# The address of every SBUF buffer in a two-layer graph network: large buffers first, on multiples of 2048 bytes

## The chip, the cores and the metric

The kernel runs on one NeuronCore of one Trainium2 chip. The metric is the device time of one execution in microseconds (us); the numbers given are the median of several executions and one profiled execution.

## What is computed

The reference is a residual block around a two-layer GraphSAGE network with 100000 nodes of 256 float32 features and 25000 edges, sorted by destination.

```python
def sage_conv(x, src, dst, W_l, b_l, W_r):
    agg = segment_sum(x[src], dst, num_segments=100000)
    deg = segment_sum(ones(25000), dst, num_segments=100000)
    return (agg / maximum(deg, 1))  @ W_l + b_l + x @ W_r

h = relu(sage_conv(x, src, dst, W1_l, b1, W1_r))
h = relu(sage_conv(h, src, dst, W2_l, b2, W2_r))
out = layernorm(x + h @ W3 + b3)            # rows of 256, eps 1e-5
```

All weights are 256 by 256. Products are float32: every operand is split into a high part in the type fp32r and a low part (the value less the high part), and three matmuls (high by high, high by low, low by high) stand for one.

## The kernel before

**Names.** P is 128 partitions, S is 4, G is 512 rows (a group), U is 4 groups (a pass), D is 256 features and K is 2 halves of the features. There are 196 groups of nodes, in 49 passes, and 49 tiles of 512 edges.

**First stage (about 35 to 2420 us).** Almost all nodes have no incoming edge, so every node is first computed as if it had none. For a group, SyncE loads 512 rows into `xn`; TensorE turns them round (`turn`, line 860); ScalarE and VectorE split the result into `xt_hi` and `xt_lo` (lines 489 and 654); TensorE multiplies by W1_r (`columns`, line 870: weights stationary, 512 columns of `xt` moving); ScalarE adds the bias, applies relu into `h_full` (line 496) and casts to `h_hi` (line 498); VectorE makes `h_lo` (line 658). The second layer is line 870 again with `h` moving, and the third is `by_rows` (line 881: 128 columns of `h` stationary, 256 columns of a weight moving). GpSimd adds the bias b3 to the input rows (`xb`, line 393), VectorE adds them to the product and takes the moments (lines 680, 692, 703), ScalarE normalises into `o` (line 509) and SyncE stores it. Each group so has 24 matmuls at line 870 and 24 at line 881, and 8 transposes. In the same passes the edges' first layer is made, one tile of edges a pass: GpSimd gathers source and destination rows into `xe` by indirect DMA (line 347), TensorE turns them, VectorE scans sums over equal destinations (`run`, `mean`, lines 732 and 738), TensorE multiplies (72 matmuls at line 881 a pass), and VectorE writes `src_h` and `dst_h` (lines 742 and 749), which SyncE stores to a table in HBM. The order on each engine is written out by hand, four groups deep, with semaphores.

**Last stage (about 2440 us to the end).** For each of 49 tiles of edges, GpSimd gathers the source rows from that table into `xn` (`fetch`, line 433: 4 indirect DMAs), SyncE loads the destination rows, the second layer is computed with the neighbours' mean and the third after it (24 matmuls at line 870 and 24 at line 881 a tile), and GpSimd scatters the finished rows from `o` to the output (`scatter`, line 444: 4 indirect DMAs). `o` has two buffers, so ScalarE (line 579) can write one only when the scatter of two tiles before has landed.

**Allocation (lines 61 to 107).** `sb(name, shape, dtype)` takes SBUF buffers one after the other, each behind the one before, rounded up to 32 bytes per partition. What stands ahead of the first is 16512 bytes per partition. The small buffers stand between the large ones, so that the start of every large buffer is set by what is ahead of it:

```python
        ident = sb("ident", [P, P])
        w_raw = sb("w_raw", [P, 5, K, D])
...
        eps = sb("eps", [P, 1])

        xn = sb("xn", [P, U, S, D])
...
        nb = sb("nb", [P, 2, S])

        xe = sb("xe", [P, 2, S, D])
```

Of the kernel before, what the change touches and what calls it, by code (L numbers as in the profile page):

```python
# [5 lines left out]
P = 128  # L6
S = 4
# [6 lines left out]
def build(nc, x, src, dst, W1_l, b1, W1_r, W2_l, b2, W2_r, W3, b3, out):  # L14
# [10 lines left out]
    f32, f32r, i32 = mybir.dt.float32, mybir.dt.float32r, mybir.dt.int32  # L25
    ALU, ACT = mybir.AluOpType, mybir.ActivationFunctionType
    N, D = x.shape
    E = src.shape[0]
    K = D // P
# [13 lines left out]
    with ExitStack() as ctx:  # L43
        def sb(name, shape, dt=f32):
            return ctx.enter_context(nc.sbuf_tensor(name, shape, dt))
# [12 lines left out]
        slot_tab = nc.dram_tensor("slot_tab", [N, 1], i32, kind="Internal").ap()  # L58
        seg_tab = nc.dram_tensor("seg_tab", [NE, 2, G], f32, kind="Internal").ap()

        ident = sb("ident", [P, P])
        w_raw = sb("w_raw", [P, 5, K, D])
        w_hi = sb("w_hi", [P, 5, K, D], f32r)
        w_lo = sb("w_lo", [P, 5, K, D], f32r)
        bias = sb("bias", [P, 2, K])
        b1_row = sb("b1_row", [P, D])
        b3_row = sb("b3_row", [P, D])
        b1_hi = sb("b1_hi", [P, K, 2], f32r)
        b1_lo = sb("b1_lo", [P, K, 2], f32r)
        bias_c = sb("bias_c", [P, K])  # L70
        eps = sb("eps", [P, 1])

        xn = sb("xn", [P, U, S, D])
        xb = sb("xb", [P, 2, S, D])
        xt_hi = sb("xt_hi", [P, 2, K, G], f32r)
# [3 lines left out]
        h_lo = sb("h_lo", [P, 3, K, G], f32r)  # L79
        y = sb("y", [P, 2, S, D])  # L80
        o = sb("o", [P, 2, S, D])
        stats = sb("stats", [P, S, 6])
        mv = sb("mv", [P, 2, S, 2])
        sd = sb("sd", [P, 2, S])
        rs = sb("rs", [P, 2, S])
        nb = sb("nb", [P, 2, S])

        xe = sb("xe", [P, 2, S, D])
        xe_hi = sb("xe_hi", [P, 2, K, G], f32r)
        xe_lo = sb("xe_lo", [P, 2, K, G], f32r)  # L90
# [6 lines left out]
        dst_h = sb("dst_h", [P, S, D])  # L97
        xdb = sb("xdb", [P, S, D])

        idx = sb("idx", [P, 3, NT], i32)  # L100
        own = sb("own", [P, NT], i32)
        base = sb("base", [P, NT], i32)
# [965 lines left out]
```

## Time and profile before

| | |
|---|---|
| median of 3 executions | 3079.15 us (3077.91 to 3080.98) |
| the profiled execution's own time | 3074.89 us |
| its span, first to last instruction | 3073.1 us |
| time around the span | 1.8 us |
| mean granted TensorE clock | 0.988 of full |

The page's engine line gives each engine's busy time as a share of the span. The views in stretches of time (first stage, last stage) tell which engine sets the pace in each; the order of instructions in time shows the distance from one matmul's start to the next, which is what a matmul costs a busy TensorE (the durations shown for single matmuls overlap). "Idle before" is the time that an engine stood still ahead of a group of instructions, with what ended it; "issue" is idle time that nothing in the profile explains. The granted clock is 1.00 at 2.4 GHz and 0.50 at 1.2 GHz.

### The profile page before, as it was taken

The numbers are of one execution on the slowest core, as the hardware profiler recorded it, in microseconds if no ns is written. First come the engines' busy times: TensorE is split into PE (matmuls) and PEld (weight loads), VectorE is DVE, ScalarE is ACT, GpSimd is POOL, SyncE is SP. The second block draws the span as 40 slices with busy tenths as digits, with TensorE's granted clock in tenths as the row PEclk, the third lists the DMA queues.
The fourth block names the chain that finished last, engine by engine and source line by source line (L and its number), as shares of the span: only waits on it lengthen the run. The fifth ranks groups of instructions, "written<-read, shape, count | busy, mean of one in ns | idle before, by whom it ended". The sixth has DMA issues, their size and how long they took to land. (4 is left out here: it accounts for less than half of the span.)

```text
span 3073.1 us, 56079 instructions
## 1 busy us (share of the span) xinstructions
PE 2906.6 (95%) x18457; PEld 2594.6 (84%) x18457; DVE 2441.1 (79%) x4001; ACT 1991.2 (65%) x2992; POOL 2157.1 (70%) x1830
## 2 busy tenths in 40 slices
PE   5999999999999999999999999999999898888885
PEld 4888888888888888888888888888888787777774
DVE  5888787878878788787887878778787797777775
ACT  4677676766767677676766767677676555454554
POOL 5777777767777677776767767676676467776766
PEclk9999999999999999999999999999999899999998
DMA  3444444444444444444444444444444465555553
GB/s 129 145 164 149 139 162 151 154 148 149 156 151 151 143 164 149 139 161 151 155 147 149 156 151 151 143 164 149 140 162 145 157 225 194 195 200 197 201 195 125
DMA packets 253118, 488.22 MB, mean 159 GB/s; under 512 B 37616, under 2 KB 165207, under 8 KB 253091
## 3 DMA queue, kind: packets, MB, share of 16 engines
q1 hardware_dynamic: 202498, 387.58, 37.2%
q0 software_dynamic: 50176, 99.91, 10.5%
q10 hardware_dynamic: 416, 0.40, 0.0%
q8 instruction: 14, 0.23, 0.0%
q14 instruction: 14, 0.11, 0.0%
HBM read 284.67 MB, written 206.22 MB: 160 GB/s over the span
## 5 line engine op out<-in xcount | busy, mean ns | idle before, releaser
L496 ACT ACTIVATE h_full<-pair,bias 128x512 f32<-128x512 f32 x784 | 532.1, 686 | 716.5 <-PE pair L870 696.4
L658 DVE TENSOR_TENSOR h_lo<-h_full,h_hi 128x1024 fp32r<-128x1024 f32 x392 | 645.8, 1647 | 196.8 <-ACT h_hi L498 171.0
L393 POOL TENSOR_TENSOR xb<-xn,b_row 128x1024 f32<-128x1024 f32 x196 | 470.5, 2401 | 312.5 <-DVE y L680 310.6
L347 POOL DMA_INDIRECT xe<-in_x_dram,e_stage x392 | 501.8, 1280 | 176.9 <-issue 97.4
L881 PE MATMUL pair<-w_hi,h_hi 128*128 128x256 f32 x1960 | 563.6, 288 | 20.9 <-DVE h_lo L658 19.0
L881 PE MATMUL pair<-w_hi,h_lo 128*128 128x256 f32 x1960 | 554.2, 283 | 0.0
L881 PE MATMUL pair<-w_lo,h_hi 128*128 128x256 f32 x1960 | 551.0, 281 | 0.0
L498 ACT CAST h_hi<-h_full 128x1024 fp32r<-128x1024 f32 x392 | 412.4, 1052 | 12.5
L870 PE MATMUL pair<-xt_hi,w_hi 128*128 128x512 f32 x980 | 406.0, 414 | 6.4 <-DVE xt_lo L654 4.3
L509 ACT ACTIVATE o<-y,nb,rs 128x256 f32<-128x256 f32 x784 | 407.0, 591 | 5.8 <-DVE nb L711 5.2
L881 PEld LDWEIGHTS pair<-w_hi,h_hi 128*128 128x128 f32 x1960 | 369.1, 188 | 41.6 <-DVE h_lo L658 31.5
L860 PE MATMUL pair<-ident,xn 128*128 128x128 f32 x2352 | 315.1, 283 | 88.0 <-DMA xn<-h_tab,c_stage 78.0
L870 PE MATMUL pair<-xt_lo,w_hi 128*128 128x512 f32 x980 | 389.6, 398 | 0.0
L870 PE MATMUL pair<-xt_hi,w_lo 128*128 128x512 f32 x980 | 388.0, 396 | 0.0
L860 PEld LDWEIGHTS pair<-ident,xn 128*128 128x128 f32 x2352 | 283.4, 146 | 121.9 <-issue 79.5
L881 PEld LDWEIGHTS pair<-w_lo,h_hi 128*128 128x128 f32 x1960 | 372.1, 190 | 2.1
L881 PEld LDWEIGHTS pair<-w_hi,h_lo 128*128 128x128 f32 x1960 | 367.8, 188 | 0.0
L680 DVE TENSOR_TENSOR y<-pair,xb 128x1024 f32<-128x1024 f32 x245 | 297.8, 1215 | 87.9 <-PE pair L881 87.9
L692 DVE BATCH_NORM_STATS2 stats<-y 128x6 f32<-128x256 f32 x980 | 344.1, 414 | 6.8
L870 PE MATMUL pair<-h_hi,w_hi 128*128 128x512 f32 x784 | 310.5, 396 | 0.0
L870 PE MATMUL pair<-h_lo,w_hi 128*128 128x512 f32 x784 | 309.8, 395 | 0.0
L870 PE MATMUL pair<-h_hi,w_lo 128*128 128x512 f32 x784 | 308.9, 394 | 0.0
(126 smaller groups left out, 6429.6 us busy)
## 6 DMA issues: line engine op xcount, KB each, us to landing
xn<-in_x_dram SPq DMA_DIRECT2D x196, 512.0 KB, 3.5
out_dram<-o SPq DMA_DIRECT2D x196, 512.0 KB
seg<-seg_tab SPq DMA_DIRECT2D x74, 512.0 KB
xdb_tab<-xdb SPq DMA_DIRECT2D x49, 512.0 KB
h_tab<-src_h SPq DMA_DIRECT2D x49, 512.0 KB
h_tab<-dst_h SPq DMA_DIRECT2D x49, 512.0 KB
xn<-h_tab SPq DMA_DIRECT2D x49, 512.0 KB
xb<-xdb_tab SPq DMA_DIRECT2D x49, 512.0 KB
```

What stands on the lines that cost most here:

```text
L347: nc.gpsimd.indirect_dma_start(out=xe[:, kind, s], out_offset=None, in_=x, in_offset=bass.IndirectOffsetOnAxis(ap=e_stage[:, kind, s:s + 1 ...
L393: nc.gpsimd.tensor_tensor(xb[:, b], xn[:, u], b3_row[:, :].unsqueeze(1).to_broadcast([P, S, D]), ALU.add).then_inc(xb_ok, 1)
L496: nc.scalar.activation(h_full[:, n, k], ps[:, k], ACT.Relu, bias=bias[:, n, k:k + 1]).then_inc(hf_ok[n], 1)
L498: nc.scalar.copy(h_hi[:, h], h_full[:, n]).then_inc(hhi_ok[n], 1)
L509: ins = nc.scalar.activation(o[:, b, s], y[:, b, s], ACT.Identity, bias=nb[:, b, s:s + 1], scale=rs[:, b, s:s + 1])
L658: nc.vector.tensor_tensor(h_lo[:, h], h_full[:, n], h_hi[:, h].bitcast(f32), ALU.subtract).then_inc(hlo_ok[n], 1)
L680: nc.vector.tensor_tensor(y[:, b].rearrange("p s d -> p (s d)"), ps[:, :, :].rearrange("p k g -> p (k g)"), xb[:, b].rearrange("p s d -> p ...
L692: ins = nc.vector.bn_stats(stats[:, s], y[:, b, s])
L860: ins = nc.tensor.transpose(ps[:, k, s * P:(s + 1) * P], rows_of[:, s, k * P:(k + 1) * P], ident[:, :])
L870: ins = nc.tensor.matmul(ps[:, m], wx[:, w, k, m * P:(m + 1) * P], a[:, k], start=first, stop=end)
L881: ins = nc.tensor.matmul(ps[:, s // 2, s % 2 * D:(s % 2 + 1) * D], a[:, k, s * P:(s + 1) * P], wx[:, w, k], start=first, stop=end)
```

## The change

Only the order of the allocations changes, and a buffer `pad` that nothing reads or writes is put ahead of them. The thirteen small buffers (`ident`, `bias`, `b1_row`, `b3_row`, `b1_hi`, `b1_lo`, `bias_c`, `eps`, `stats`, `mv`, `sd`, `rs`, `nb`) move behind the last large one, ahead of the small ones that stood there already. No instruction, wait, DMA or loop is touched: on all five queues the built program has the same instructions with the same waits in the same order, and differs in the addresses that they carry.

```diff
-        ident = sb("ident", [P, P])
+        pad = sb("pad", [P, 480])
         w_raw = sb("w_raw", [P, 5, K, D])
         w_hi = sb("w_hi", [P, 5, K, D], f32r)
         w_lo = sb("w_lo", [P, 5, K, D], f32r)
-        bias = sb("bias", [P, 2, K])
-        b1_row = sb("b1_row", [P, D])
...
-        eps = sb("eps", [P, 1])
-
         xn = sb("xn", [P, U, S, D])
...
         o = sb("o", [P, 2, S, D])
-        stats = sb("stats", [P, S, 6])
...
-        nb = sb("nb", [P, 2, S])
-
         xe = sb("xe", [P, 2, S, D])
...
         xdb = sb("xdb", [P, S, D])
 
+        ident = sb("ident", [P, P])
+        bias = sb("bias", [P, 2, K])
+        b1_row = sb("b1_row", [P, D])
...
+        nb = sb("nb", [P, 2, S])
         idx = sb("idx", [P, 3, NT], i32)
```

Start of each buffer in bytes per partition, as the built programs have them, and what is left over after the last multiple of 2048. Buffers of one row stand one behind the other without a gap, and each has a size that is a multiple of 2048.

| buffers | first start before | left over | first start after | left over |
|---|---|---|---|---|
| `w_raw`, `w_hi`, `w_lo` | 17024 | 640 | 18432 | 0 |
| `xn`, `xb`, `xt_hi`, `xt_lo`, `h_full`, `h_hi`, `h_lo`, `y`, `o` | 49952 | 800 | 49152 | 0 |
| `xe`, `xe_hi`, `xe_lo`, `seg`, `run`, `mean`, `mean_hi`, `mean_lo`, `src_h`, `dst_h`, `xdb` | 140320 | 1056 | 139264 | 0 |
| `ident` | 16512 | 128 | 196608 | 0 |
| `b1_row` | 47776 | 672 | 197152 | 544 |
| `b3_row` | 48800 | 1696 | 198176 | 1568 |
| `idx` | 197664 | 1056 | 199584 | 928 |

All starts, before and after, are multiples of 32. Before, the weights' and `ident`'s are multiples of 128 as well, and those of the other two large groups lie 32 past a multiple of 64.

## Rows read from the trace of the kernel before

**Rows 1.** Page, part 1: busy us, share of the span, instructions.
```profile
PE 2906.6 (95%) x18457; PEld 2594.6 (84%) x18457; DVE 2441.1 (79%) x4001; ACT 1991.2 (65%) x2992; POOL 2157.1 (70%) x1830
```

**Rows 2.** Engines' busy us by stretch: first stage, then last stage.
```profile
core 0: us, PE busy (x) PEld busy (x) DVE busy (x) ACT busy (x) POOL busy (x), PEclk, DMA share, GB/s
100.00:2390.00 2290.00, 2274.08 (x14724) 2040.05 (x14723) 1861.78 (x3025) 1605.86 (x2410) 1640.95 (x1275) 1.00 0.46 151
...
2470.00:3050.00 580.00, 495.70 (x2929) 433.94 (x2927) 459.72 (x787) 299.74 (x464) 407.63 (x446) 0.97 0.58 197
```

**Rows 3.** TensorE in order of time, first stage: start us, duration us, instruction.
```profile
1200.30 0.29 PE L881 MATMUL pair<-w_hi,h_hi 128*128 128x256 f32 x1
...
1203.18 0.39 PE L870 MATMUL pair<-h_hi,w_hi 128*128 128x512 f32 x1
...
1205.97 1.03 PE L860 MATMUL pair<-ident,xn 128*128 128x128 f32 x8
...
1207.08 0.40 PE L870 MATMUL pair<-xt_hi,w_lo 128*128 128x512 f32 x1
...
1209.65 1.03 PE L860 MATMUL pair<-ident,xe 128*128 128x128 f32 x8
```

**Rows 4.** The same view, between the stages, at the lower clock.
```profile
2419.59 0.41 PE L881 MATMUL pair<-w_hi,h_lo 128*128 128x256 f32 x1
...
2421.08 0.41 PE L881 MATMUL pair<-w_hi,h_hi 128*128 128x256 f32 x1
```

**Rows 5.** Stretch view of the lower clock.
```profile
2420.50:2421.20 0.70, 0.70 (x5) 0.70 (x5) 0.00 (x0) 0.00 (x0) 0.38 (x1) 0.50 0.88 263
```

**Rows 6.** Groups by line: shapes, count | busy us, mean ns | idle before, releaser.
```profile
L658 DVE TENSOR_TENSOR h_lo<-h_full,h_hi 128x1024 fp32r<-128x1024 f32 x392 | 645.8, 1647 | 196.8 <-ACT h_hi L498 171.0 <-issue 25.7
...
L807 DVE TENSOR_TENSOR h_lo<-h_full,h_hi 128x1024 fp32r<-128x1024 f32 x49 | 60.0, 1225 | 12.4 <-ACT h_hi L568 6.9 <-issue 2.1
...
L803 DVE TENSOR_TENSOR xt_lo<-mean,xt_hi 128x1024 fp32r<-128x1024 f32 x49 | 59.7, 1218 | 103.3 <-ACT xt_hi L558 84.5 <-issue 18.8
...
L745 DVE TENSOR_TENSOR mean_lo<-mean,mean_hi 128x1024 fp32r<-128x1024 f32 x49 | 59.5, 1215 | 0.0
```

**Rows 7.** The same view, ScalarE's casts of 1024 columns.
```profile
L498 ACT CAST h_hi<-h_full 128x1024 fp32r<-128x1024 f32 x392 | 412.4, 1052 | 12.5
...
L522 ACT CAST mean_hi<-mean 128x1024 fp32r<-128x1024 f32 x49 | 51.3, 1047 | 0.0
L558 ACT CAST xt_hi<-mean 128x1024 fp32r<-128x1024 f32 x49 | 51.1, 1042 | 30.8 <-DVE mean L793 24.3 <-issue 6.5
```

**Rows 8.** The same view, GpSimd's additions of 1024 columns.
```profile
L393 POOL TENSOR_TENSOR xb<-xn,b_row 128x1024 f32<-128x1024 f32 x196 | 470.5, 2401 | 312.5 <-DVE y L680 310.6
...
L400 POOL TENSOR_TENSOR xdb<-xe,b_row 128x1024 f32<-128x1024 f32 x49 | 118.1, 2410 | 0.0
```

**Rows 9.** Groups by line in the last stage, 2470 to 3050 us.
```profile
L444 POOL DMA_INDIRECT out_dram<-o,c_stage x186 | 206.0, 1107 | 92.4 <-issue 85.3 <-ACT o L579 6.2 <-PE pair L860 0.9
L433 POOL DMA_INDIRECT xn<-h_tab,c_stage x171 | 180.8, 1058 | 80.1 <-issue 57.2 <-POOL c_stage L430 22.9
```

**Rows 10.** Waits in the last stage: waiter, released by, us in total, times, longest.
```profile
ACT o L579 <- DMA out_dram<-o,c_stage: 152.9, 37, 8.0
...
PE pair L860 <- DMA xn<-h_tab,c_stage: 75.8, 35, 4.2
```

**Rows 11.** Waits in the first stage, 200 to 2300 us.
```profile
PEld pair L881 <- DVE h_lo L658: 25.3, 45, 0.6
...
PE pair L881 <- DVE h_lo L658: 14.6, 44, 0.3
```

More of the change, by code:

```diff
@@ L64, in build @@
         w_lo = sb("w_lo", [P, 5, K, D], f32r)
-        bias = sb("bias", [P, 2, K])
-        b1_row = sb("b1_row", [P, D])
[L67 to L70, printed above, removed]
-        eps = sb("eps", [P, 1])
         xn = sb("xn", [P, U, S, D])
@@ L81, in build @@
         o = sb("o", [P, 2, S, D])
-        stats = sb("stats", [P, S, 6])
-        mv = sb("mv", [P, 2, S, 2])
-        sd = sb("sd", [P, 2, S])
-        rs = sb("rs", [P, 2, S])
-        nb = sb("nb", [P, 2, S])
         xe = sb("xe", [P, 2, S, D])
@@ L98, in build @@
         xdb = sb("xdb", [P, S, D])
+        ident = sb("ident", [P, P])
+        bias = sb("bias", [P, 2, K])
+        b1_row = sb("b1_row", [P, D])
+        b3_row = sb("b3_row", [P, D])
+        b1_hi = sb("b1_hi", [P, K, 2], f32r)
+        b1_lo = sb("b1_lo", [P, K, 2], f32r)
+        bias_c = sb("bias_c", [P, K])
+        eps = sb("eps", [P, 1])
+        stats = sb("stats", [P, S, 6])
+        mv = sb("mv", [P, 2, S, 2])
+        sd = sb("sd", [P, 2, S])
+        rs = sb("rs", [P, 2, S])
+        nb = sb("nb", [P, 2, S])
         idx = sb("idx", [P, 3, NT], i32)
```

## The prediction

> **What bounds the kernel now.** I began with the engines' busy time over the whole span [rows 1]: TensorE is busy 95% of it, the next engine, VectorE, 79%. That is a mean over two unlike stages, so the next view is the one by stretch [rows 2]. In the first stage TensorE is busy 2274.08 of 2290 us, 99.3%, at the full granted clock. Nothing that another engine or a DMA gains can shorten this stage by more than the 16 us that TensorE is idle in it; a change of what a matmul costs goes into the time in full. In the last stage no engine is full: TensorE is busy 495.70 of 580 us, and its clock is 0.97. There the groups by line answer: GpSimd's busy time, 407.63 us [rows 2], and the idle time ahead of its two kinds of indirect DMA, 92.4 and 80.1 us [rows 9], make 580.1 us, so GpSimd is at work on its queue all the time. Of that idle time only 6.2 and 0.9 us wait for another engine; the rest is "issue" and GpSimd's own small copies. ScalarE waits 152.9 us for scatters to land and TensorE 75.8 us for gathered rows [rows 10], which looks like a stage bound by DMA; but with GpSimd's queue full, an earlier landing would only let them wait for GpSimd's next instruction instead.
>
> So two prices decide: a matmul in the first stage, and an indirect DMA's time on GpSimd in the last.
>
> **The change, part by part.** No instruction is added, removed or moved, on no queue, so there is no step to count: every term is a number of instructions times what the new address takes from or adds to one of them.
>
> *TensorE.* The order of instructions in time gives the price [rows 3]: 24 matmuls of 256 columns start from 1200.30 to 1203.18 us, 0.1200 us each; 12 of 512 columns from 1203.18 to 1205.97, 0.2325 us each; 11 more, with `xt` moving, from 1207.08 to 1209.65, 0.2336 us each. What the columns alone would take is seen where the clock was 0.50 [rows 5]: 7 matmuls of 256 in 1.49 us [rows 4], 0.2129 us each, half of which is 0.1064 at full clock, and 0.2129 for 512 columns. So a matmul of 256 has 0.0136 us over its columns and one of 512 has 0.0196. If the addresses cause this, the change could take it away. The first stage has 196 × 24 = 4704 matmuls of 512 and 196 × 24 + 49 × 72 = 8232 of 256, so all of the excess is 92 + 112 = 204 us.
>
> I take none of it, because the two kinds already differ in alignment. At line 881 the moving operand is a weight, which starts at a multiple of 128 bytes already; at line 870 it is `xt` or `h`, 32 past a multiple of 64. Per column the aligned one has the larger excess: 0.0136/256 against 0.0196/512, 53 against 38 millionths of a us. The stationary operand is the other way round (aligned at line 870, not at 881), so a cost on that side is not excluded by this pair; it stays in the range.
>
> The other end is a loss: operands that now all start at the same place may meet. The nearest row is the spread that equal matmuls show among themselves, 0.2336 less 0.2325, 0.0011 us; on all 12936 matmuls of the stage that is 14 us. I take nothing, since the buffers that meet (`xt`, `h_full`, `h_hi`, `h_lo`, `xb`, `y`, `o`) already share one remainder, 800, and keep their distances from each other; only weights against these, and these against the edges' buffers, change.
>
> *VectorE, ScalarE, GpSimd.* Here the trace holds a test, since buffers with the remainders 800 and 1056 do the same work. VectorE's subtraction of 1024 columns takes 1225 ns with all operands at 800 (line 807), 1218 mixed (803), 1215 with all at 1056 (745) [rows 6]. ScalarE's cast takes 1052, 1047 and 1042 [rows 7]; GpSimd's addition 2401 and 2410 [rows 8]. These are differences of 1%, on engines that hide under TensorE. The same subtraction takes 1647 ns at line 658 with the same buffers as at 807: what runs beside it matters, the address less. What this could cost or give the end is bounded by TensorE's waits for it, 25.3 + 14.6 = 40 us in 2100 us [rows 11]; I take 0, as nothing beside it changes.
>
> What these rows say of addresses can be set against a rule. The Trainium skill, "SBUF — State Buffer", section "Door 1: The DMA port swizzle", says that SBUF is read in lines of 16 bytes and that crossing into a new one costs; by that, starts at multiples of 32 are as good as starts at multiples of 2048, and the sum is 0. The rows by remainder agree with it, though none has a remainder of 0.
>
> *DMA.* Stage one has its DMA engines at a share of 0.46, the last stage at 0.58 [rows 2]; no transfer sets the pace of either. If every SBUF access of a DMA became cheaper, the last stage could give back the 7.1 us in which GpSimd waits for others [rows 9], no more; if dearer, the same cover (GpSimd's full queue) hides it at first. I take 0.
>
> *The small buffers.* Their remainders change by other amounts, but they are read in operations that hide under the engines above; `pad` is never touched. 0.
>
> **The sum.** 3074.9 us for the profiled execution, plus 0. The median of the runs shown is 4.3 us above that execution (0.14%), with 3 us between the fastest and the slowest, so I forecast the median of before, **3079 us**. About 0.2%, 6.2 us, is what a measurement of this kernel can tell from no change.
>
> **Rivals.**
>
> *A, matmuls become cheaper (faster).* If what a matmul of 512 has more than one of 256 (0.0196 − 0.0136 = 0.0060 us) is the price of its moving operand's start, 4704 × 0.0060 = 28 us go: 3051. If all of the excess on both operands goes, 204 us: 2875. For it: TensorE is the bound, and something holds it above its columns at full clock that is not there at half clock. Against it: the aligned weights as moving operand, above. Chance 0.15, of which 0.05 for more than 34 us.
> The Trainium skill, "TensorE: Matmul & The Clock Gate", section "Back-to-back issue gap", gives 518 cycles for 512 columns, that is 216 ns; the rows show 232 to 234 ns here, and by its figure an estimate of 4704 × 17 ns, 80 us, could go if the address were the reason.
>
> *B, operands meet (slower).* All large buffers now start at one remainder, so a matmul's two reads, weight and activation, walk through SBUF in step, beside the writes of ScalarE and VectorE to buffers of the same remainder. Its place is lines 870 and 881 in the first stage, its price the spread that equal matmuls already show, 0.0011 us: 12936 × 0.0011 = 14 us, 3093. It decides from 0.0005 us a matmul on (6.2 us / 12936). For it: this spread exists at equal clock and shape, so something beside a matmul does touch it, and there is no idle time to hide it. Against it: `h`, `xt` and `xe` reads show no more than that with different remainders. Chance 0.20, of which 0.08 for more than 17 us.
>
> *C, DMAs become cheaper (faster, a little).* Gathers, scatters and stores touch SBUF at starts 32 past a multiple of 64 now. The place is the last stage; the gain is GpSimd's 7.1 us of waits: 3072. For it: the waits for landing in rows 10 are long. Against it: GpSimd's own issue fills the stage. Chance 0.13.
> The Trainium skill, "DMA: Bandwidth & Descriptors", section "How a descriptor splits into AXI transactions", says that a descriptor which does not start at a multiple of 256 bytes begins at the boundary below and fetches bytes that it does not use; a row of 1 KB that starts 32 past one would take 5 transactions in place of 4, and now 4. No row of before shows a transfer at a multiple of 256 to compare.
>
> **How the numbers follow.** No measurable change 0.52, A 0.15, B 0.20, C 0.13. Faster by over 0.2% is A and C, 0.28; slower is B, 0.20; within is 0.52. The forecast alone would reach from 3073 to 3085. The range takes in A's smaller price, 3051, with some of the unknown on the stationary side, down to 3045, and B's 14 us with a little more, up to 3096. Left out are A's larger gains, 0.05, and B's larger losses, 0.08.
>
> **What the profile after would show.** Right: distances of 0.120 and 0.233 us in the same places, subtractions, casts and additions within 1% of the rows, TensorE again 99% busy in the first stage and GpSimd's busy and idle time again the whole of the last. A shows as 0.227 us or less at line 870 (or less than 0.119 at 881), B as distances longer by 0.0005 us or more with the same clock, C as unchanged distances with the last stage shorter. The forecast is wrong in its reason, even with the time unchanged, if gains in one stage pay for losses in the other.

## The result and the profile after

The changed kernel takes 3063.76 us (median of 5 executions, 3061.99 to 3064.64) against 3078.21 us for the kernel before on the same chip (5 executions, 3075.53 to 3080.98): a ratio of 0.9952, with a 95% interval of 0.9937 to 0.9966. That is 14 us less, beyond the 0.2% that can be told from no change. Its profiled execution has a span of 3061.0 us, 12.1 less than that of before. The forecast was no measurable change, so its likeliest case did not come; rival A, cheaper matmuls, did, in part.

Line numbers of the changed kernel are one lower: line 869 is 870 of before, 880 is 881, 657 is 658. First the page's engine line, which answers to [rows 1].

```profile
PE 2895.9 (95%) x18457; PEld 2602.3 (85%) x18457; DVE 2444.5 (80%) x4001; ACT 1996.3 (65%) x2992; POOL 2163.2 (71%) x1830
```

The engines' busy time by stretch, as in [rows 2]: TensorE still is at work nearly all of the first stage, with 55 more matmul records in the same 2290 us, and idle for 5.7 us more of it. In the last stage the work of a stretch is about the same (its first 512-column matmul comes 10 us earlier than before, so the same 580 us reach nearer to its end).

```profile
100.00:2390.00 2290.00, 2268.38 (x14779) 2045.50 (x14778) 1873.09 (x3038) 1617.27 (x2420) 1653.59 (x1277) 1.00 0.46 151
2470.00:3050.00 580.00, 488.81 (x2860) 433.76 (x2858) 451.52 (x779) 294.75 (x458) 407.17 (x447) 0.94 0.55 194
```

TensorE in order of time, at the place of the program that [rows 3] show.

```profile
1194.73 0.28 PE L880 MATMUL pair<-w_hi,h_hi 128*128 128x256 f32 x1
...
1197.25 0.40 PE L869 MATMUL pair<-h_hi,w_hi 128*128 128x512 f32 x1
...
1200.00 1.03 PE L859 MATMUL pair<-ident,xn 128*128 128x128 f32 x8
...
1201.11 0.40 PE L869 MATMUL pair<-xt_hi,w_lo 128*128 128x512 f32 x1
...
1203.62 1.04 PE L859 MATMUL pair<-ident,xe 128*128 128x128 f32 x8
```

21 matmuls of 256 columns take 2.52 us, 0.1200 each, as before. 12 of 512 columns take 2.75 us, 0.2292 each in place of 0.2325, and 11 more 2.51 us, 0.2282 in place of 0.2336. Over the whole first stage the mean distance from one 512-column matmul to the next is 228.8 ns against 233.7, and most are at 226 or 227.

So 4.9 ns a matmul were gained, 84 times a pass, 407 ns of the 48.52 us of a pass. A pass became only 180 ns shorter (48.34 us). Adding up the distances between all starts of TensorE's instructions in a pass, by kind, shows where the rest went: the two places where line 880 follows the transposes of edges became 214 ns longer together (986 against 772 ns). These are waits for `h_lo` on VectorE, which answer to [rows 11]. A weight load (PEld) and the matmul behind it wait for the same `h_lo` at the same time, so the two rows are not to be added up; the distances between starts count each wait once.

```profile
PEld pair L880 <- DVE h_lo L657: 40.1, 87, 0.8
...
PE pair L880 <- DVE h_lo L657: 19.7, 44, 0.5
```

The other engines' prices are the old ones: subtraction 1661 ns (1647), cast 1051 (1052), GpSimd's addition 2400 (2401) [rows 6 to 8].

```profile
L657 DVE TENSOR_TENSOR h_lo<-h_full,h_hi 128x1024 fp32r<-128x1024 f32 x392 | 651.1, 1661 | 187.8 <-ACT h_hi L497 187.7
L392 POOL TENSOR_TENSOR xb<-xn,b_row 128x1024 f32<-128x1024 f32 x196 | 470.4, 2400 | 297.4 <-DVE y L679 295.4
...
L497 ACT CAST h_hi<-h_full 128x1024 fp32r<-128x1024 f32 x392 | 412.0, 1051 | 12.5
```

The last stage, as in [rows 9, 10]: GpSimd's 407.17 us busy and the idle time ahead of its DMAs, 94.2 and 79.1 us, make 580.5 of 580 us. Its queue is still what paces this stage, which from its first to its last 512-column matmul on `xe` takes 600.7 us against 602.4.

```profile
L443 POOL DMA_INDIRECT out_dram<-o,c_stage x190 | 213.3, 1123 | 94.2 <-issue 71.9 <-ACT o L578 17.5 <-POOL c_stage L438 3.9
L432 POOL DMA_INDIRECT xn<-h_tab,c_stage x168 | 174.4, 1038 | 79.1 <-issue 43.6 <-POOL c_stage L429 35.6
```

From the first 512-column matmul to the last of the first stage it is 2373.6 us against 2382.6. So of 12.1 us of the span 9.0 come from the first stage, 1.7 from the last, and the rest from its two ends and the stretch between the stages. The medians differ by 14.4 us, so some 5 us of the gain lie outside the first stage.

### The profile page after: what moved, and what is told of

It is laid out like the page before. It is cut to its first block and busy times, and to the rows that moved or that the text cites. A ratio compares the mean times of both kernels' runs of the same rounds, so it can differ in the third digit from the quotient of the medians.

```text
span 3061.0 us, 56079 instructions
## 1 busy us (share of the span) xinstructions
PE 2895.9 (95%) x18457; PEld 2602.3 (85%) x18457; DVE 2444.5 (80%) x4001; ACT 1996.3 (65%) x2992; POOL 2163.2 (71%) x1830
## 5 line engine op out<-in xcount | busy, mean ns | idle before, releaser
L657 DVE TENSOR_TENSOR h_lo<-h_full,h_hi 128x1024 fp32r<-128x1024 f32 x392 | 651.1, 1661 | 187.8 <-ACT h_hi L497 187.7
L880 PEld LDWEIGHTS pair<-w_hi,h_hi 128*128 128x128 f32 x1960 | 376.8, 192 | 51.7 <-DVE h_lo L657 47.7
L497 ACT CAST h_hi<-h_full 128x1024 fp32r<-128x1024 f32 x392 | 412.0, 1051 | 12.5
L859 PE MATMUL pair<-ident,xn 128*128 128x128 f32 x2352 | 322.9, 288 | 86.6 <-DMA xn<-h_tab,c_stage 76.9
L859 PEld LDWEIGHTS pair<-ident,xn 128*128 128x128 f32 x2352 | 290.3, 148 | 120.3 <-issue 77.5
L880 PEld LDWEIGHTS pair<-w_hi,h_lo 128*128 128x128 f32 x1960 | 377.2, 192 | 0.0
```

What stands on the lines that cost most here:

```text
L497: nc.scalar.copy(h_hi[:, h], h_full[:, n]).then_inc(hhi_ok[n], 1)
L657: nc.vector.tensor_tensor(h_lo[:, h], h_full[:, n], h_hi[:, h].bitcast(f32), ALU.subtract).then_inc(hlo_ok[n], 1)
L859: ins = nc.tensor.transpose(ps[:, k, s * P:(s + 1) * P], rows_of[:, s, k * P:(k + 1) * P], ident[:, :])
L880: ins = nc.tensor.matmul(ps[:, s // 2, s % 2 * D:(s % 2 + 1) * D], a[:, k, s * P:(s + 1) * P], wx[:, w, k], start=first, stop=end)
```

## The experiments

Below, "512" and "256" are mean distances in ns between the starts of neighbouring matmuls of that many columns in the first stage (512 from lines 870 or 869, 256 from 881 or 880), worked out from every instruction of the trace between 100 and 2380 us; a pass is the mean time of one of the 49 passes there. "Distance" is how far the activations' buffers start after the weights' buffers, modulo 256; the buffers of one matmul always belong to these two kinds (`mean_hi` and `mean_lo` of line 881 count as activations, but in `moving_32` and `others_32` they stay with the other buffers). Ratios are to the kernel before.

| kernel | weights, activations past a multiple of 2048 | distance | 512 | 256 (`h`) | pass, us | median, us | ratio (95% interval) |
|---|---|---|---|---|---|---|---|
| before | 640, 800 and 1056 | 160 | 233.7 | 119.9 | 48.52 | 3078 | 1 |
| the change | 0, 0 | 0 | 228.8 | 119.8 | 48.34 | 3063.76 | 0.9952 (0.9937 to 0.9966) |
| `all_32` | 32, 32 | 0 | 229.6 | 119.8 | 48.34 | 3071.28 | 0.9968 (0.9955 to 0.9980) |
| `all_64` | 64, 64 | 0 | 228.8 | 119.8 | 48.33 | 3067.99 | 0.9963 (0.9951 to 0.9976) |
| `others_32` | 0, 0; others 32 | 0 | 229.2 | 119.7 | 48.24 | 3063.82 | 0.9961 (0.9947 to 0.9974) |
| `moving_32` | 0, 32; others 0 | 32 | 233.1 | 118.2 | 48.31 | 3064.24 | 0.9958 (0.9943 to 0.9973) |
| `dist_64` | 0, 64 | 64 | 229.4 | 114.0 | 47.51 | 3030.15 | 0.9847 (0.9833 to 0.9860) |
| `dist_128` | 0, 128 | 128 | 232.2 | 119.3 | 48.38 | 3068.82 | 0.9970 (0.9960 to 0.9980) |
| `before_32_more` | 640, 832 and 1088 | 192 | 233.4 | 117.7 | 48.22 | 3064.18 | 0.9952 (0.9939 to 0.9965) |
| `weights_32` | 32, 0 | 224 | 232.9 | 116.6 | 48.06 | 3049.62 | 0.9908 (0.9893 to 0.9923) |

### Four layouts, for the start of the moving operand

After the result I held theory 1: a matmul of 512 columns costs more when its moving operand starts 32 past a multiple of 64. Theory 2 gave the gain to the order of the buffers and to multiples of 2048, theory 3 to the buffers that DMAs and other engines use.

`all_32` shifts all large buffers of the changed kernel by 32 bytes, with their distances kept:

```diff
-        pad = sb("pad", [P, 480])
+        pad = sb("pad", [P, 488])
```

> The changed kernel with the pad 32 bytes longer: all large buffers and the identity start 32 past a multiple of 2048, distances between them unchanged. Theory 1 (what counts is whether the moving operand of a matmul starts at a multiple of 64 bytes): 512-column matmuls start 0.233 us apart again instead of 0.227, and the time goes back to 3076 to 3080 us, or up to 55 us above that if the 256-column matmuls, whose moving weights are now 32 off as well, lose 0.0067 us each. Theory 2 (the order of the buffers, small ones out of the way, or their distances give the gain): stays at 3062 to 3066. Theory 3 (start of the buffers that DMAs and the other engines use): 0.227 us apart, time back to 3078 through other rows.

Measured: 229.6 and 119.8 ns, the same pass as the change. The moving operands of 512 columns are 32 past a multiple of 64 again, and nothing in the first stage came back: theory 1 falls, and so does the need for multiples of 2048, as far as the matmuls go. Theory 3 falls for the first stage. Outside it, half of the time did come back: the median is 7.5 us above the change's, and in the traced executions that lies in the last stage, 608.5 against 600.7 us. What there is to this stands at `others_32`.

`all_64` has `[P, 496]` there.

> The changed kernel with the pad 64 bytes longer: all large buffers start 64 past a multiple of 2048. Theory 1 (a multiple of 64 is enough): 0.227 us, time 3062 to 3066. Rival (a larger multiple is needed, 128 to 2048): 0.233 us, 3076 to 3080.

Measured: 228.8 and 119.8 ns, again the change's. By itself it would have spoken for theory 1.

`before_32_more` puts 32 unused bytes into the kernel before:

```diff
         eps = sb("eps", [P, 1])
+        gap = sb("gap", [P, 8])
```

> The kernel before with an unused buffer of 32 bytes ahead of xn, nothing else: the two groups of large buffers start at 832 and 1088 past a multiple of 2048, both multiples of 64; the weights stay at 640. Theory 1: these 32 bytes do all that the change does, 0.227 us and 3062 to 3066. Theory 2 (order, or multiples of 2048): 0.233 us and 3076 to 3080.

Measured: the change's time, 3064.18 us, but another way. The 512-column matmuls stay at 233.4 ns, and those of 256 columns, which the change left alone, go from 119.9 to 117.7. Neither theory 1 nor 2 has that.

`moving_32` places the six activation buffers of 512-column matmuls last, 32 past a multiple of 2048:

```diff
-        xt_hi = sb("xt_hi", [P, 2, K, G], f32r)
...
         xdb = sb("xdb", [P, S, D])
+        gap = sb("gap", [P, 8])
+        xt_hi = sb("xt_hi", [P, 2, K, G], f32r)
+        xt_lo = sb("xt_lo", [P, 2, K, G], f32r)
+        h_hi = sb("h_hi", [P, 3, K, G], f32r)
...
+        xe_lo = sb("xe_lo", [P, 2, K, G], f32r)
+        gap_2 = sb("gap_2", [P, 8])
```

> The changed kernel with only the six buffers that are moving operands of 512-column matmuls (xt_hi, xt_lo, h_hi, h_lo, xe_hi, xe_lo) 32 past a multiple of 2048; they are also the stationary operands of 256-column ones; all other large buffers at multiples of 2048. Theory 1: 0.233 us, 3076 to 3080. Theory 3 (the gain comes from buffers that DMAs, ScalarE, VectorE or GpSimd use): 0.227 us, 3062 to 3066.

Measured: 233.1 ns as theory 1 had it, but 118.2 for 256 columns, and the change's time. Against `all_32`, where the same buffers have the same remainder and the weights moved along, 512 columns differ by 3.5 ns. What the first four runs have in common is the distance between a matmul's two operands; that is theory 4.

### TensorE alone, at sixteen distances

A kernel of its own: one pair of weight buffers, sixteen activation buffers `xa` to `xp`, each 32 bytes further on modulo 512. It leaves out the whole computation, and ran in one execution; from 20 us on the granted clock is 1.00 as long as matmuls run.

```python
for r in range(2):
    for a in xs:                 # xa: distance 0, xb: 32, xc: 64, ...
        columns(a, pair[0])      # 12 matmuls of 512 columns
        columns(a, pair[1])      # 12 more
        by_rows(a, pair[2])      # 24 of 256 columns, weights moving
```

> TensorE alone, on constant data: the same streams of 24 matmuls of 512 columns (weights stationary) and 24 of 256 columns (weights moving) as the first stage has, for sixteen activation buffers that start 0, 32, 64 ... 480 bytes further from the weights' start, modulo 512; the stream is run twice. It leaves out the whole computation and stores constants. Theory 4 (formed after the first four runs, where the spacing did not follow the start of the moving operand but the distance between the two operands' starts): 0.227 and 0.120 us at distance 0, about 0.233 and 0.118 at 32 and 192, 0.234 and 0.120 at 160, and the same again 256 bytes on. Rival 5 (other engines' accesses to SBUF make the difference, through where their buffers lie): with no other engine at work the spacing is the same at all distances.

TensorE in order of time, second round; line 63 is the form with 512 columns, line 72 that with 256. Distances 0, 32 and 64 are `xa`, `xb` and `xc`:

```profile
155.81 0.40 PE L63 MATMUL pair<-xa,w_hi 128*128 128x512 f32 x1
...
161.26 0.28 PE L72 MATMUL pair<-w_hi,xa 128*128 128x256 f32 x1
...
164.13 0.40 PE L63 MATMUL pair<-xb,w_hi 128*128 128x512 f32 x1
...
169.73 0.28 PE L72 MATMUL pair<-w_hi,xb 128*128 128x256 f32 x1
...
172.57 0.39 PE L63 MATMUL pair<-xc,w_hi 128*128 128x512 f32 x1
...
178.08 0.28 PE L72 MATMUL pair<-w_hi,xc 128*128 128x256 f32 x1
...
180.82 0.40 PE L63 MATMUL pair<-xd,w_hi 128*128 128x512 f32 x1
...
197.70 0.40 PE L63 MATMUL pair<-xf,w_hi 128*128 128x512 f32 x1
...
203.31 0.28 PE L72 MATMUL pair<-w_hi,xf 128*128 128x256 f32 x1
...
206.18 0.40 PE L63 MATMUL pair<-xg,w_hi 128*128 128x512 f32 x1
```

From row to row are 24 matmuls: at distance 0, 5.45 us and 2.87 us, or 227 and 120 ns each; at 32, 5.60 and 2.84; at 64, 5.51 and 2.74, or 230 and 114; at 160 (`xf`), 5.61 and 2.87. The mean distances of the second round:

| distance | 0 | 32 | 64 | 96 | 128 | 160 | 192 | 224 |
|---|---|---|---|---|---|---|---|---|
| 512 columns, ns | 227.1 | 233.5 | 229.4 | 234.0 | 232.4 | 233.8 | 233.7 | 233.0 |
| 256 columns, ns | 119.7 | 118.2 | 114.0 | 118.7 | 118.4 | 119.5 | 117.8 | 116.8 |

The eight further buffers, at 256 to 480, repeat these within 0.2 ns. No other engine computes meanwhile, so the difference does not come from their accesses (the rival to theory 4 falls too). These are the numbers of the kernels in the table above, at 0 (the change), 32 (`moving_32`), 160 (before) and 192 (`before_32_more`), within 0.5 ns, but for 512 columns at 0, where the whole kernel has 228.8 to 229.6. The weights start at a multiple of 2048 here and 640 past one in the kernel before, and at 160 the two agree within 0.4 ns.

The distance does not settle the price of each matmul by itself, though; the matmuls just ahead count as well. In the changed kernel the eleven distances in a run of twelve with `h` moving are 233, 236, 228, 233 and 231 ns in the mean, and then six times 227. That is why the full kernel does not reach the mean of 227.1. The figures are those of long runs of like matmuls.

### Layouts that follow from it

`others_32` keeps weights and the six operands together at multiples of 2048 and puts 32 bytes ahead of everything else:

```diff
         w_lo = sb("w_lo", [P, 5, K, D], f32r)
+        xt_hi = sb("xt_hi", [P, 2, K, G], f32r)
...
+        xe_lo = sb("xe_lo", [P, 2, K, G], f32r)
+        gap = sb("gap", [P, 8])
         xn = sb("xn", [P, U, S, D])
```

> The changed kernel with the weights and the six operands xt_hi, xt_lo, h_hi, h_lo, xe_hi, xe_lo at multiples of 2048, and all other large buffers 32 past one: what DMAs, GpSimd, and most of what ScalarE and VectorE use is back at the odd starts. Theory 4: distance 0 stays, so 512-column matmuls stay near 0.2285 us, 256-column ones at 0.120, and the time at 3061 to 3067. Theory 3 (the other engines' or DMAs' starts matter): 3071 to 3080.

Measured: 229.2 and 119.7 ns, 3063.82 us. For the distances of the matmuls, the starts of all buffers that DMAs fill and drain, and of most that other engines use, are worth nothing.

The equal median hides two differences. The first stage of the traced execution takes 2369.1 us, 4.5 less than the change's, so the rest of the time is longer by as much. The median less the first stage of the trace is 690.2 us for the change, 690.2 for `moving_32`, and 689.6 and 690.6 for two kernels that follow, `weights_32` and `after_xdb_first`: these are the four in which every large buffer that DMAs fill or drain in the two stages starts at a multiple of 2048. It is 694.7 here, 695.6 for the kernel before, and 691.4 (`dist_128`) to 697.6 (`all_32`) for the seven others. So these starts go with some 5 us outside the first stage, about a third of the change's gain. Whether the DMAs gain by them or the engines that use the same buffers, and in which instruction, no run tells; and as each first stage was traced in one execution, the size is an estimate.

Part of the shorter pass comes from `mean_hi` and `mean_lo`, which start 32 past the weights here. At line 881 their matmuls take turns, six and six, with matmuls of `xe` at distance 0. Both kinds take 118.2 ns there, while `xe` among its own kind takes 119.7. In `moving_32`, where `mean` is at 0 and `xe` at 32, they take 118.4 and 118.2. Here too a matmul's own two operands do not settle its price alone.

`dist_64` and `dist_128` put 64 or 128 unused bytes between weights and activations:

```diff
         w_lo = sb("w_lo", [P, 5, K, D], f32r)
+        gap = sb("gap", [P, 16])
         xn = sb("xn", [P, U, S, D])
```

> The changed kernel with 64 unused bytes between the weights and xn: weights at multiples of 2048, all other large buffers 64 past one, distance 64. Theory 1 as first stated (moving operand at a multiple of 64): 0.227 us. Theory 4 (distance): 512-column matmuls near 0.233 us, 256-column ones between 0.1177 and 0.120, time 3058 to 3072.

> The same with 128 unused bytes, distance 128. Theory 1: 0.227 us. Theory 4: 512-column matmuls near 0.233 us if only a distance of 0 gives the lower spacing, 256-column ones between 0.1177 and 0.120; time 3058 to 3079.

Measured at 64: 229.4 and 114.0 ns, 3030.15 us, 34 us better than the change. Both distances and the time lie outside what I expected; the sixteen distances had not been seen when that was written. TensorE there, in the first stage:

```profile
1150.61 0.38 PE L881 MATMUL pair<-w_hi,h_hi 128*128 128x256 f32 x1 [0.55 <-DVE h_lo L658]
...
1153.46 0.39 PE L870 MATMUL pair<-h_hi,w_hi 128*128 128x512 f32 x1
...
1156.21 1.04 PE L860 MATMUL pair<-ident,xn 128*128 128x128 f32 x8
```

24 matmuls of 256 take 2.85 us from the first start (that first one waits longer for its successor after the transposes), 12 of 512 2.75 us; and the wait for `h_lo` is 0.55 us, where a like place shows 0.34 in the kernel before and 0.44 in the changed one. At 128: 232.2 and 119.3 ns, where TensorE alone had 118.4; 3068.82 us.

`weights_32` is the test of the whole rule with a distance not tried in the kernel, with the weights alone off their multiple of 64:

```diff
-        pad = sb("pad", [P, 480])
+        pad = sb("pad", [P, 488])
...
         w_lo = sb("w_lo", [P, 5, K, D], f32r)
+        gap = sb("gap", [P, 504])
```

> The changed kernel with the weights 32 past a multiple of 2048 and everything else on one, so that the activations' distance from them is -32, or 224 modulo 256. The run with TensorE alone gave 0.2330 us for 512 columns and 0.1168 for 256 at 224. Theory 4: the same here, so the time is better than the changed kernel's although the weights left their multiple of 64: 3050 to 3060 us. Theory 1 (moving operand at a multiple of 64): 512 columns at 0.227, 256 columns slower than 0.120, 3064 or more.

Measured: 232.9 and 116.6 ns, 3049.62 us, just under the time expected. A misaligned weight makes the kernel faster than the change.

### Where the rest of the gain went

The wait for `h_lo` in [rows 11] grew with the change. VectorE's subtraction at line 658 takes 1647 ns in the mean but 1225 at line 807 [rows 6]: in some groups it takes twice as long while GpSimd adds into `xb` or `xdb`. The Trainium skill, "SBUF — State Buffer", section "Who interferes with whom", says that a VectorE instruction with two SBUF inputs and a GpSimd instruction that reads SBUF shut each other out; the trace agrees, 2.65 us in place of 1.23 for one that starts inside the addition into `xdb` and ends 1.09 us after it. GpSimd and VectorE in the changed kernel, in order of time:

```profile
1198.83 2.39 POOL L392 TENSOR_TENSOR xb<-xn,b_row 128x1024 f32<-128x1024 f32 x1 [4.84 <-DVE y L679]
...
1201.17 2.40 POOL L399 TENSOR_TENSOR xdb<-xe,b_row 128x1024 f32<-128x1024 f32 x1
...
1202.01 2.65 DVE L657 TENSOR_TENSOR h_lo<-h_full,h_hi 128x1024 fp32r<-128x1024 f32 x1 [1.41 <-ACT h_hi L497]
```

GpSimd idles 4.84 us ahead of the addition into `xb`, so I put `xdb` first:

```diff
                 for u in range(U):
                     g = i * U + u
+                    if u == 0:
+                        pool.wait_ge(xd_in, 16 * S * (i + 1))
+                        after(pool, xdb_out, 16 * i)
+                        nc.gpsimd.tensor_tensor(xdb[:, :, :], xe[:, 1], ...).then_inc(xdb_ok, 1)
                     pool.wait_ge(x_in[u], 16 * (i + 1))
                     after(pool, y_ok, g - 1)
                     nc.gpsimd.tensor_tensor(xb[:, b], xn[:, u], ...).then_inc(xb_ok, 1)
...
                     if u == 0:
-                        pool.wait_ge(xd_in, 16 * S * (i + 1))
-                        after(pool, xdb_out, 16 * i)
-                        nc.gpsimd.tensor_tensor(xdb[:, :, :], xe[:, 1], ...).then_inc(xdb_ok, 1)
                         batch(i, 0, phase)
```

> The changed kernel with one GpSimd instruction moved: in the first group of a pass the addition into xdb stands ahead of the addition into xb, in the time in which GpSimd waits for y, so that it no longer runs while VectorE makes h_lo. If the rest of the matmuls' gain was given back to waits for h_lo (0.44 and 0.16 us a pass), these go and a pass gets shorter by 0.3 to 0.6 us: 3034 to 3050 us against 3063.8 of the changed kernel. If the gain was lost elsewhere: no change, 3060 to 3067.

> The kernel before with the same GpSimd instruction moved, the addresses as before. Its waits for h_lo are shorter (0.34 us a pass), so it gains less: 3058 to 3072 us. With both this and the changed kernel free of the wait, the difference between them should be 96 x 5 ns a pass, some 23 us, where the change alone gave 14.

Measured with the change's addresses: 3056.46 us, 0.9932 (0.9918 to 0.9945); with those of before: 3073.59 us, 0.9984 (0.9975 to 0.9993). Both gained less than expected. The difference between the two is 17 us where 23 were expected and the change alone gave 14; a pass differs by 286 ns where it differed by 180. The subtraction's mean fell to 1496 ns, and one of the two waits a pass went; the other stayed, as these rows of the kernel with the change's addresses show (waits, 200 to 2300 us):

```profile
PEld pair L881 <- DVE h_lo L658: 28.4, 44, 0.7
...
PE pair L881 <- DVE h_lo L658: 17.9, 44, 0.5
```

The two places after the edges' transposes together are 707 ns a pass now, against 599 with the addresses of before, so 108 ns are still given back. That accounts for the difference: 395 ns of matmuls less 108 is 287. What I expected had both waits gone. Each kernel with `xdb` first also loses once what it gains later: at about 50 us one wait ahead of line 870 is 6.8 us, against 2.5 in the changed kernel and 2.4 in the one before. So with the change's addresses a pass is 305 ns shorter, within what I expected, but the whole is only 7 us faster.

The last kernel has both, distance 64 and `xdb` first.

> Distance 64 together with the moved GpSimd instruction: if the wait for h_lo (0.4 to 0.6 us a pass) is what remains there too, 3000 to 3015 us against 3030.

Measured: 3019.42 us, 0.9815 (0.9802 to 0.9829), a little above what was expected; the wait at the start (6.8 us) and one of the two waits a pass are there as well. It is the fastest version found, 44 us under the change.

## Why the prediction was right or wrong

**The view of the bound was right.** TensorE paces the first stage, so that a matmul's price counts; GpSimd's queue paces the last, which changed by 1.7 us in the traced executions.

**The term for TensorE was wrong.** "I take none of it, because the two kinds already differ in alignment" is the step that failed. The comparison of lines 881 and 870 looked at one operand's start at a time. What counts is the distance between the two operands of a matmul, and both lines had the same one, 160, with the roles exchanged; that pair of rows could not show it. The prediction even named what moved ("only weights against these"), but as a possible loss. The term measured −407 ns a pass of matmuls, 20 us in 49 passes, of which the first stage kept 9.0.

**Rival A came with a wrong reason and nearly its size.** It put the price on the start of the moving operand, 0.0060 us for 4704 matmuls, 28 us. `all_32` has that start off a multiple of 64 and keeps the gain. 4.9 ns were measured, because not all matmuls in the full kernel reach the 227 ns of TensorE alone. The range took in the measured time only because it reached down to this price, so that it holds is luck.

**What was left out is the next wait.** Half of the gain, 214 of 407 ns a pass, went into TensorE's waits for `h_lo`. The prediction had these waits in [rows 11] but used them only to bound VectorE's own price, and took A's gain in full. Its 40 us also counts one wait twice, as weight load and matmul wait together; views of the kernel before, one for each:

```profile
1124.35 0.19 PEld L881 LDWEIGHTS pair<-w_hi,h_hi 128*128 128x128 f32 x1 [0.58 <-DVE h_lo L658]
...
1124.35 0.38 PE L881 MATMUL pair<-w_hi,h_hi 128*128 128x256 f32 x1 [0.34 <-DVE h_lo L658]
```

That half of A's 28 us is the 14 us measured is a coincidence: the first stage gave 9.0, and some 5 came from outside it.

**The term for DMA, 0, is in doubt.** Rival C saw 7.1 us at most, in waits of GpSimd. The some 5 us outside the first stage go with the starts of the buffers that DMAs use (`others_32`), as C had it. That they are these waits is not shown: GpSimd's idle time ahead of its DMAs did not fall (94.2 and 79.1 us, before 92.4 and 80.1), and of it 17.5 us wait for ScalarE, before 6.2.

**Rival B did not come:** its operands in step at one remainder are the change's, and 512 columns got faster there. The prices of VectorE, ScalarE and GpSimd were rightly taken as unchanged. The chance of 0.52 on no change was too high for an engine that is 99% busy, where 0.5 ns a matmul can be measured.

**The rules.** The Trainium skill, "SBUF — State Buffer", section "Door 1: The DMA port swizzle", has lines of 16 bytes, by which starts at multiples of 32 would all be alike; the distances differ by up to 7 ns a matmul, so for TensorE's two reads together the measurement decides. The Trainium skill, "TensorE: Matmul & The Clock Gate", section "Step-by-step: what each phase is for", says that loading the next weights takes no read bandwidth from a running matmul, since there are two read ports; the rows show the price of a matmul changing with the distance of these two operands, in all ten layouts. That the two meet in the same part of SBUF is an argument from this, not something a run shows.

**Open.** The last stage took from 600.7 to 608.5 us in the runs with layouts, without following the distances (608.5 with `all_32`, 602.4 with `all_64`). What moves it by 1%, and what the some 5 us outside the first stage consist of, was not found. Which of the two operands is held up was not tried either, nor whether it is a matmul's own weights that count or those of the next, as both always lay at the same distance in a run of like matmuls.

## What to carry to other kernels

If TensorE is the bound, measure the distance between matmul starts and compare it with the columns alone; where it is above, move the weights against the activations by multiples of 32 bytes and measure again, in a kernel of TensorE alone that tries all distances in one run. A buffer of 64 unused bytes was worth 34 us here, multiples of 2048 for everything some 5 us at most. And price a gain on the bounding engine against its next wait: the same rows that show the wait before tell how much of the gain it can swallow.

## What the runs showed of the hardware that was not expected

The time from one fp32r matmul to the next, each with weights of its own, depends, in long runs of like matmuls, on how far the activations start after the weights, modulo 256 bytes: 227 to 234 ns for 512 columns (activations moving), 114 to 120 ns for 256 (weights moving). The best distance for one form is not the best for the other (0 and 64), and 64 is near the best for both. At distance 0 it does not depend on where both start together (0, 32 and 64 past a multiple of 2048 gave 228.8, 229.6 and 228.8 ns). It takes up to five matmuls to settle after another kind (233, 236, 228, 233, 231 and then 227 ns), and where two kinds take turns, six and six, both go at one pace (118.2 to 118.4 ns, with one at 32 and the other at 0).
